# A relational layer of a graph network: products for every node and gathered sums, in place of masks and scatters

## The chip, the core and the metric

The kernel runs on one core of one Trainium2 chip. The core has a matrix engine (TensorE, "PE" in the profile; its weight loads are "PEld"), a vector engine (DVE), a scalar engine (ACT), GpSimd (POOL) and SyncE (SP), which here only issues transfers, and it moves data between the chip's memory (DRAM) and its own SBUF with 16 DMA engines. The metric is the time of one execution on the device in microseconds, from the first to the last instruction and a little around it; less is better.

## The reference, cut to what matters

Four graph layers run one after the other over 50,000 nodes of 128 floats and 50,000 edges `src -> dst`, sorted by `dst`. Each normalises the state `x`, clips it at zero and adds its result to `x`. The change is in the last one, which has eight relations:

```python
h = jnp.maximum(_layernorm(x, axis=-1), 0.0)
hr = jnp.einsum('nd,rdo->rno', h, weight)          # weight is 8 x 128 x 128
msg = hr[edge_type, src]                           # one row for each edge
agg = jax.ops.segment_sum(msg, dst, num_segments=num_entities)
x = x + jax.nn.relu(agg + h @ self_loop_weight + bias)
```

Node `dst` of an edge is drawn as 50000 u² with u uniform, so the nodes with low numbers receive most edges. Everything is float32.

## The kernel before, in words

**Stages.** The program is a row of stages with a barrier between them: `setup`, `route`, `enter`, `attend` (layer 0), `weigh` (layer 1), `norm` (layer 2, first part), `close` (layer 2, second part) and `relate` (layer 3). Each stage's tiles carry its name as a prefix. Between stages the node tables lie in DRAM. A group is 512 nodes (or 512 edges), laid out as 128 partitions times 4; there are 98 groups of either kind, and they are walked from the last to the first.

**The merge path.** `attend`, `weigh`, `norm` and `close` sum messages with the class `Merge`. Edges sorted by `dst` and nodes are cut into tiles of 128, and the path through both has 784 steps, taken in 98 slices of 8. For each tile of 128 edges POOL issues one indirect gather into a ring of 64 tiles (`gathers`, L1400); a gather may run ahead only as far as slots of the ring are free, and it is POOL that counts them as landed. DVE builds a 0/1 matrix for each step (`pick`, L1431, four steps in one instruction), and PE multiplies it with a tile of the ring into a bank of PSUM (`sums`, L1471). How many slices must be done before a group of nodes is complete is read from a table (`pace`). When the group's slices are done PE clears the bank that it will need three groups later (L1476), which signals that the group's sum is complete.

**`close` before.** In `close` ACT scales the bank by one over the degree (`scaled_sums`, L1783), DVE adds the stored other part of the state (L2276), takes the mean and variance (L1754, L1757) and, once in four groups, the inverse root. The new state goes out as rows of 130 floats: 128 of `x`, then the scale and the shift of the next layer's normalisation. TensorE has nothing to do but the merge: `tensor_start(te, apart=False)` makes it read the next slice's route inside the slice loop.

**`relate` before.** The class `Layer` walks the edges in groups of 512 and the nodes beside them, at a pace given by `need`. For a group of edges POOL gathers four tiles of state rows (L738), ACT normalises them (L830), PE turns them (`pt`, L869), ACT moves that to `ehT` (L838), DVE makes eight masked copies `mk`, one for each relation (L781), and PE multiplies each with its relation's matrix into one bank `pm` (L875). DVE then sums along runs of equal `dst` with a scan (L793), PE turns the result back (`pr`, L850), ACT moves it to `row` (L842), and POOL scatters four tiles of rows into the table `sums` (L750), where only the first edge of a run has a valid place. For a group of nodes SP loads state and sums, ACT normalises, PE turns (`phT`, L1078) and multiplies with the self-loop matrix (`pv`, L2329), and DVE adds and stores. The table `sums` was filled with zeros in `enter` by SP (L501).

The list of DMA issues on SP (one queue, served in order on all 16 DMA engines) and the order in which each engine meets its steps are written out by hand in the `body` functions: `t.at(k)` is the work on the group that is `k` groups behind the newest.

## Time and profile before

| | us |
|---|---|
| median of 3 runs | 5637.46 (5637.37 to 5644.8) |
| profiled execution, its own time | 5645.72 |
| its span | 5644.0 |
| TensorE busy | 4248.0 (75%), mean granted clock 0.854 |
| DVE busy | 3464.8 (61%) |
| POOL busy | 3489.3 (62%) |
| ACT busy | 2394.0 (42%) |
| bytes moved | 783.04 MB, 139 GB/s over the span |

The stages stand one behind the other in the span: `setup` and `route` from 0 to 122, `enter` to about 632, `attend` to about 2024 with the barriers on both sides, `weigh` to 2790, `norm` to 3834, `close` to 4456 and `relate` to the end. Since a barrier parts them, what a change is worth is the sum of what it does to each stage's length, and the busy shares over the whole span say little. The granted clock is TensorE's: 1.00 stands for 2.4 GHz, and a value of 0.5 for 1.2 GHz; a value between is a mixture of the two over the stretch.

### The profile page before, as it was taken

What the parts mean: (1) busy time and instruction counts of PE and PEld (TensorE: products, weight loads), DVE (VectorE), ACT (ScalarE), POOL (GpSimd) and SP (SyncE); (2) the same over time, 40 slices, a digit from 0 to 9 for tenths busy, and PEclk for the clock granted to TensorE, in tenths of its full rate; (3) what the DMA queues carried; (4) which work ended last, traced back from release to release, by engine and by line L of the source; (5) the groups of instructions that cost most, each with busy time, mean ns of one, the idle gap of its engine ahead of it and who ended that gap; (6) DMA issues with size and microseconds to landing.
All of it is one profiled execution on the core that took longest, in us unless ns stands there. A gap on an engine that the chain in (4) does not pass through costs nothing. (4 is left out here: it accounts for less than half of the span.)

```text
span 5644.0 us, 104606 instructions
## 1 busy us (share of the span) xinstructions
PE 4248.0 (75%) x20702; PEld 3012.5 (53%) x20703; DVE 3464.8 (61%) x11450; ACT 2394.0 (42%) x5908; POOL 3489.3 (62%) x3294
## 2 busy tenths in 40 slices
PE   1899488777777436666599999995566688888887
PEld 0888455444545225555466777764455444444444
DVE  3999257676776268787623333335666567777776
ACT  0999345555555234444333333321221143444433
POOL 2777588756788826346552223446557677777776
PEclk9999798787877558888899999997667799999998
DMA  3999446655555335555454444435666344444445
GB/s 66 313 328 331 138 105 154 146 134 137 141 134 129 83 92 160 143 156 146 133 136 122 128 123 126 129 104 123 132 128 129 76 115 122 122 118 116 118 111 102
DMA packets 949405, 783.04 MB, mean 139 GB/s; under 512 B 86768, under 2 KB 805645, under 8 KB 948974
## 3 DMA queue, kind: packets, MB, share of 16 engines
q1 hardware_dynamic: 795038, 568.31, 35.3%
q0 software_dynamic: 139104, 197.12, 16.4%
q10 hardware_dynamic: 14832, 13.51, 1.2%
q14 instruction: 362, 2.97, 0.2%
q8 instruction: 69, 1.13, 0.1%
HBM read 430.30 MB, written 359.82 MB: 140 GB/s over the span
## 5 line engine op out<-in xcount | busy, mean ns | idle before, releaser
L875 PE MATMUL relate_pm<-relate_mk,const_Wrel 128*128 128x512 f32 x1616 | 757.4, 624 | 80.3 <-DVE relate_mk L781 80.3
L1400 POOL DMA_INDIRECT norm_ring<-t_h,const_gidx x391 | 386.2, 988 | 628.9 <-PE norm_sums L1471 466.9
L1581 POOL DMA_INDIRECT attend_ring<-t_nodeq,const_qidx x392 | 626.8, 1599 | 119.5 <-issue 119.2
L1400 POOL DMA_INDIRECT weigh_ring<-t_h,const_gidx x391 | 383.2, 980 | 385.1 <-PE weigh_sums L1471 171.7
L738 POOL DMA_INDIRECT relate_got<-t_state,relate_gi x416 | 478.3, 1150 | 146.5 <-issue 123.7
L1400 POOL DMA_INDIRECT close_ring<-t_mix,const_gidx x391 | 398.8, 1020 | 267.3 <-issue 105.8
L875 PEld LDWEIGHTS relate_pm<-relate_mk,const_Wrel 128*128 128x128 f32 x1616 | 316.8, 202 | 451.7 <-issue 300.2
L1565 POOL DMA_INDIRECT attend_ring<-t_node,const_gidx x392 | 403.4, 1029 | 235.9 <-issue 112.2
L781 DVE SCALAR_TENSOR_TENSOR relate_mk<-relate_marks,relate_ehT 128x512 f32<-128x512 uint8 x808 | 500.4, 687 | 61.1 <-ACT relate_ehT L838 42.5
L750 POOL DMA_INDIRECT t_sums<-relate_row,relate_si x392 | 437.8, 1117 | 123.1 <-issue 118.6
L1471 PE MATMUL close_sums<-close_ring,close_pick 128*128 x1568 | 314.5, 382 | 165.9 <-DVE close_pick L1431 118.8
L1682 PE MATMUL attend_sums<-attend_ring,attend_pick 128*128 x1568 | 429.2, 423 | 0.2
L1471 PE MATMUL weigh_sums<-weigh_ring,weigh_pick 128*128 x1568 | 261.3, 334 | 216.1 <-DVE weigh_pick L1427 169.9
L830 ACT ACTIVATE relate_act<-relate_got 128x128 f32<-128x128 f32 x412 | 169.8, 482 | 559.6 <-DMA relate_got<-t_state,relate_gi 556.0
L2150 DVE COPY norm_agT<-norm_pT 128x512 f32<-128x512 f32 x98 | 67.8, 691 | 546.8 <-PE norm_pT L1747 543.9
L1471 PEld LDWEIGHTS close_sums<-close_ring,close_pick 128*128 128x128 f32 x1568 | 290.6, 286 | 201.9 <-issue 201.9
L1682 PEld LDWEIGHTS attend_sums<-attend_ring,attend_pick 128*128 128x128 f32 x1568 | 346.1, 272 | 42.4 <-issue 0.5
L2216 PE MATMUL norm_po<-const_W,norm_fT 128*128 128x256 f32 x1568 | 356.0, 380 | 13.0 <-ACT norm_fT L2181 7.0
L1471 PEld LDWEIGHTS weigh_sums<-weigh_ring,weigh_pick 128*128 128x128 f32 x1568 | 239.7, 240 | 234.4 <-issue 233.2
L2181 ACT ACTIVATE norm_fT<-norm_pf,const_bns 128x512 f32<-128x512 f32 x196 | 152.6, 778 | 489.4 <-PE norm_pf L2194 486.9
L2216 PEld LDWEIGHTS norm_po<-const_W,norm_fT 128*128 128x128 f32 x1568 | 295.9, 190 | 102.2 <-issue 54.1
L1680 PE MATMUL attend_degrees<-const_one,attend_pick 128*128 128x1 bf16 x784 | 150.1, 191 | 241.2 <-DVE attend_pick L1431 234.8
(297 smaller groups left out, 10013.4 us busy)
## 6 DMA issues: line engine op xcount, KB each, us to landing
t_node<-enter_hp SPq DMA_DIRECT2D x97, 512.0 KB
t_state<-close_xo SPq DMA_DIRECT2D x97, 260.0 KB
relate_x<-t_state SPq DMA_DIRECT2D x97, 260.0 KB
t_sums<-const_zeros SPq DMA_DIRECT2D x97, 258.0 KB
relate_ag<-t_sums SPq DMA_DIRECT2D x97, 258.0 KB
enter_x<-in_x_dram SPq DMA_DIRECT2D x97, 256.0 KB
t_xb<-enter_xb SPq DMA_DIRECT2D x97, 256.0 KB, 3.4
t_nodeq<-enter_hq SPq DMA_DIRECT2D x97, 256.0 KB
```

Of the source, the lines that this page charges most:

```text
L738: pl.indirect_dma_start(out=self.got[:, g.slot, q], out_offset=None, in_=self.s[self.table][:, :], in_offset=bass.IndirectOffsetOnAxis(ap= ...
L750: pl.indirect_dma_start(out=self.s["sums"][:, :], out_offset=bass.IndirectOffsetOnAxis(ap=self.si[:, g.slot, q:q + 1], axis=0), in_=self.r ...
L781: dve.scalar_tensor_tensor(self.mk[:, r % self.MK], self.marks[:, g.slot, 1, :], float(r), self.hT[:, g.half], ALU.is_equal, ALU.mult).the ...
L830: last = act.activation(self.act[:, g.half, q], self.got[:, g.slot, q, 0:D], ACT.Relu, bias=self.got[:, g.slot, q, D + 1:D + 2], scale=sel ...
L875: te.matmul(self.pm[g.half % len(self.pm)][:, :], self.c["Wrel"][:, r, :], self.mk[:, r % self.MK], start=r == 0, stop=r == self.R - 1).th ...
L1400: pl.indirect_dma_start(out=self.ring[:, (t % RING) * D:(t % RING + 1) * D], out_offset=None, in_=self.table[:, :], in_offset=bass.Indirec ...
L1471: last = te.matmul(self.sums[:, bass.ds(out, P)], self.pick[:, k], self.ring[:, bass.ds(row, D)], start=False, stop=False, skip_group_chec ...
L1565: pl.indirect_dma_start(out=self.ring[:, (t % RING) * 2 * D:(t % RING + 1) * 2 * D], out_offset=None, in_=self.table[:, :], in_offset=bass ...
L1581: pl.indirect_dma_start(out=self.ring[:, (t % RING) * 2 * D + D:(t % RING + 1) * 2 * D], out_offset=None, in_=self.side_table[:, :], in_of ...
L1682: last = te.matmul(self.sums[:, bass.ds(out, P)], self.pick[:, k], self.ring[:, bass.ds(row * 2, D)], start=False, stop=False, skip_group_ ...
L2181: act.activation(fT[:, g.slot(2), k], pf[:, :], ACT.Relu, bias=c["bns"][:, 2 + k:3 + k], scale=c["bns"][:, k:k + 1]).then_inc(f_done, 1)
L2216: last = te.matmul(po[:, q * 2 * D:(q + 1) * 2 * D], fT[:, g.slot(2), k, q * P:(q + 1) * P], c["W2"][:, k, :], start=k == 0, stop=k == 1)
```

## The change

`relate` no longer computes eight masked products for each edge. Instead:

- `close` computes, for each of the 98 groups of nodes, all eight relations' rows `hr` of every node. ACT normalises and clips (`h`), PE turns (`pT`), DVE moves that to `hT`, and PE makes eight products of 128x128 with 128x512 into three banks `pr`, from which ACT copies each to `hr`. SP stores `hr` (2 MB a group, in runs of 4 KB), the turned `hT` (256 KB a group) and the state `x3` (256 KB a group, rows of 512 bytes). The pipeline of the stage is 8 groups deep and was 5, and the route is read apart from the slice loop.
- `relate` is a `Merge` stage like `close` was: POOL gathers from the table `hr` by 8 * source + relation (`ridx`), PE adds with the same 0/1 matrices, then adds to the same bank four self-loop products and one product that spreads the bias (one row of ones with the bias four times). DVE clips, adds `x3` and writes `o`. ACT has no work.
- `setup` loses two of its six edge lists (`prev`, `nxt`), both scans, the carry, the marks and the `need` table, and gains `ridx`. `enter` loses the 98 stores of zeros. The loops of `attend` and `close` are unrolled once less at their start.

```diff
@@ setup
-            n = edge_list(sp, dst, a["dst"]) + edge_list(sp, prev, a["dst"], -1)
-            n += edge_list(sp, nxt, a["dst"], 1) + edge_list(sp, srci, a["src"])
-            n += edge_list(sp, typi, a["edge_type_8"]) + edge_list(sp, ew, a["edge_weight"])
+            edge_list(sp, dst, a["dst"])
+            edge_list(sp, srci, a["src"])
+            edge_list(sp, typi, a["edge_type_8"])
+            edge_list(sp, ew, a["edge_weight"])
+            step(dve.scalar_tensor_tensor(rel[:, :], src[:, :], 8.0, rel[:, :], ALU.mult, ALU.add))
@@ enter
-                    z = nodes(s["sums"], g)
-                    sp.dma_start(z, c["zeros"][0:g.parts]).then_inc(cleared, 16)
@@ close, sync
-                for g in t.four(1, 2):
-                    sp.wait_ge(nb_done, g.turn(4) + 1)
-                    xo_stored.store(sp, s["state0"], xo, g, XW)
+                if g := t.at(2):
+                    done(sp, x_done, g)
+                    xo_stored.store(sp, s["x3"], xo, g)
+                if g := t.at(7):
+                    done(sp, hT_done, g)
+                    sp.dma_start(across(s["h3T"], g), hT[:, g.slot(4)]).then_inc(hT_stored[g.slot(4)], 16)
+                if g := t.at(8):
+                    sp.wait_ge(piece_moved, g.n * 8 + 8)
+                    hr_stored.store(sp, by_node, hr, g, 8 * D)
@@ close, vector
+                if g := t.at(6):
+                    done(dve, ht_done, g)
+                    g.emptied(dve, hT_stored)
+                    ahead(dve, piece_done, Block(g.n * 8 + 7, 0, 0), 32)
+                    dve.tensor_copy(hT[:, g.slot(4)], pT[:, :]).then_inc(hT_done, 1)
@@ close, scalar (behind the scaled sums of t.at(0))
+                if g := t.at(7):
+                    hr_stored.drained(act, g)
+                    for j in range(8):
+                        act.wait_ge(piece_done, g.n * 8 + (j + 1))
+                        act.activation(hr[:, g.slot(4), j // 2, (j % 2) * 4 * D:(j % 2 + 1) * 4 * D], pr[j % 3][:, :],
+                                       ACT.Copy).then_inc(piece_moved, 1)
+                if g := t.at(5):
+                    act.wait_ge(nb_done, g.turn(4) + 1)
+                    ahead(act, ht_done, g, 4)
+                    for q in range(Q):
+                        at = g.slot(4) * Q + q
+                        last = act.activation(h[:, g.slot(4), q], xo[:, g.slot(8), q], ACT.Relu,
+                                              bias=nb[:, g.slot(8) // 4, at:at + 1], scale=rs[:, g.slot(8) // 4, at:at + 1])
+                    last.then_inc(h_done, 1)
@@ close, tensor
+                if g := t.at(6):
+                    done(te, h_done, g)
+                    ahead(te, hT_done, g, 1)
+                    turned(te, pT, h, g.slot(4), c).then_inc(ht_done, 1)
+                if g := t.at(7):
+                    done(te, hT_done, g)
+                    for j in range(8):
+                        before = j - 2 if j >= 3 else (-1, 0, -2)[j]
+                        if not (isinstance(g.n, int) and g.n * 8 + before < 1):
+                            te.wait_ge(piece_moved, g.n * 8 + before)
+                        te.matmul(pr[j % 3][:, :], hT[:, g.slot(4), (j // 2) * P:(j // 2 + 1) * P],
+                                  c["Wrel"][:, (j % 2) * 4:(j % 2 + 1) * 4, :].rearrange("p r w -> p (r w)"),
+                                  start=True, stop=True).then_inc(piece_done, 1)
@@ relate (new body; the class Layer is gone)
+        m = Merge(ph, c, s["hr"], index="ridx")
...
+                    dve.scalar_tensor_tensor(o[:, g.slot(4)], q4(m.bank(g)), 0.0, x[:, g.slot(4)],
+                                             ALU.max, ALU.add).then_inc(m.agg_moved, 1)
...
+                    until(g)
+                    g.filled(te, hT_loaded)
+                    for q in range(Q):
+                        te.matmul(m.bank(g)[:, q * P:(q + 1) * P], hT[:, g.slot(4), q * P:(q + 1) * P], c["Wself"][:, :],
+                                  start=False, stop=False, skip_group_check=True)
+                    te.matmul(m.bank(g), c["ones"][:, :], c["b3s4"][:, :, :].rearrange("p q w -> p (q w)"),
+                              start=False, stop=False, skip_group_check=True)
+                    if not (isinstance(g.n, int) and g.n == 0):
+                        te.wait_ge(m.agg_moved, g.n)
+                    m.clear(te, Block(g.n + 3, g.i, g.k + 3)).then_inc(m.agg_done, 1)
```

How the order on the engines moves is seen at three places. The first is TensorE's in the middle of `close`, from the last merge product of a slice to the next group. Before, the slice loop ends with reading the route (`const_routes`), then the bank is cleared:

```order
L1471 MATMUL close_sums<-close_ring,close_pick 128x128
L1460 ISA
L1471 MATMUL close_sums<-close_ring,close_pick 128x128
L1509 ISA
L1447 ISA
L1447 TENSOR_LOAD const_routes
L1448 REGISTER_ALU
L1507 UNCONDITIONAL_BRANCH
L1476 MATMUL close_sums<-const_blank 128x512
L1519 TENSOR_LOAD const_pace
```

And now, where the clear (`const_blank`) is followed by the turning of another group's `h` and by the eight products, and the route for the next slice is read behind them:

```order
L894 ISA
L905 MATMUL close_sums<-close_ring,close_pick 128x128
L943 ISA
L945 COMPARE_AND_BRANCH
L946 ISA
L881 REGISTER_ALU
L881 TENSOR_LOAD const_routes
L882 REGISTER_ALU
L945 UNCONDITIONAL_BRANCH
L910 MATMUL close_sums<-const_blank 128x512
L1181 MATMUL close_pT<-const_ident,close_h 128x128 x4
L1795 MATMUL close_pr<-const_Wrel,close_hT 128x512 x8
```

Between two slices' merge products there stood only a clear and reads of tables; now four transposes and eight wide products stand there.

The second place is ACT's in `close`. Before, a group is four scaled copies (L1783), and nothing else:

```order
L1783 ACTIVATE close_ag<-close_sums,const_rdt 128x128
L100 REGISTER_ALU
L1783 ISA
L1783 ACTIVATE close_ag<-close_sums,const_rdt 128x128
L1783 ISA
```

And now, from the last two of the eight copies `hr` of one group over the normalising of another to the first scaled sum (L1217) of the next:

```order
L1764 REGISTER_ALU
L1765 ACTIVATE close_hr<-close_pr 128x512
L1764 REGISTER_ALU
L1765 ACTIVATE close_hr<-close_pr 128x512
L1772 ACTIVATE close_h<-close_xo,close_nb,close_rs 128x128 x4
L91 REGISTER_ALU
L1217 ISA
L1217 ACTIVATE close_ag<-close_sums,const_rdt 128x128
```

The four instructions that make `h` stand behind the eight copies, and ahead of the next group's scaled sums.

The third is TensorE's in `relate`. Before, in the loop over groups, behind the last masked product (L875):

```order
L875 MATMUL relate_pm<-relate_mk,const_Wrel 128x512
L2329 MATMUL relate_pv<-const_Wself,relate_hT 128x128 x4
L100 REGISTER_ALU
L1078 MATMUL relate_phT<-const_ident,relate_h 128x128 x4
L850 MATMUL relate_pr<-const_ident,relate_run 128x128 x4
L100 REGISTER_ALU
L869 MATMUL relate_pt<-const_ident,relate_act 128x128 x4
L874 ISA
L875 MATMUL relate_pm<-relate_mk,const_Wrel 128x512
```

And now, from the last merge product of a slice over the self-loop products (L1863), the bias (L1865) and the clear to the next slice:

```order
L905 MATMUL relate_sums<-relate_ring,relate_pick 128x128
L943 ISA
L881 ISA
L881 TENSOR_LOAD const_routes
L882 REGISTER_ALU
L941 UNCONDITIONAL_BRANCH
L1863 MATMUL relate_sums<-const_Wself,relate_hT 128x128 x4
L1865 MATMUL relate_sums<-const_b3s,const_ones 128x512
L910 MATMUL relate_sums<-const_blank 128x512
L953 TENSOR_LOAD const_pace
L941 UNCONDITIONAL_BRANCH
```

The eight masked products and two of the three sets of transposes are gone, the third set (`phT`) too, and the route is read inside the slice loop, as it was in `close` before.

## Rows read from the trace of the kernel before

**Rows 1.** Stretches by stage: `weigh`, `norm`, `close`, `relate`.

```profile
core 0: us, PE busy (x) PEld busy (x) DVE busy (x) ACT busy (x) POOL busy (x), PEclk, DMA share, GB/s
...
2024.00:2790.00 766.00, 458.86 (x2852) 394.59 (x2850) 590.72 (x2376) 337.86 (x957) 383.24 (x391) 0.81 0.52 144
2790.00:3834.00 1044.00, 1001.71 (x4806) 717.56 (x4807) 327.26 (x493) 358.43 (x786) 386.21 (x391) 0.99 0.46 124
3834.00:4456.00 622.00, 361.38 (x1669) 299.98 (x1667) 381.14 (x1404) 111.72 (x392) 398.84 (x391) 0.68 0.62 125
4456.00:5644.00 1188.00, 985.37 (x3596) 552.76 (x3596) 844.37 (x1509) 471.04 (x1103) 916.07 (x808) 0.90 0.44 113
```

**Rows 2.** Instruction groups of `close`: count, busy us, mean ns, idle before.

```profile
L1400 POOL DMA_INDIRECT close_ring<-t_mix,const_gidx x391 | 398.8, 1020 | 267.3 <-issue 105.8 <-PE close_sums L1471 89.8 <-POOLq L137 63.4
...
L1471 PE MATMUL close_sums<-close_ring,close_pick 128*128 x1568 | 314.5, 382 | 165.9 <-DVE close_pick L1431 118.8 <-POOLq L1405 24.2 <-issue 14.4
...
L1783 ACT ACTIVATE close_ag<-close_sums,const_rdt 128x128 f32<-128x128 f32 x392 | 111.7, 368 | 503.8 <-PE close_sums L1476 503.8
```

**Rows 3.** TensorE in order of time in `relate`: start, duration.

```profile
4807.57 7.03 PE L875 MATMUL relate_pm<-relate_mk,const_Wrel 128*128 128x512 f32 x16
4814.44 1.05 PE L2329 MATMUL relate_pv<-const_Wself,relate_hT 128*128 128x128 f32 x8
4815.33 0.60 PE L1078 MATMUL relate_phT<-const_ident,relate_h 128*128 128x128 f32 x4
```

**Rows 4.** TensorE in order of time in `norm`, same columns.

```profile
3228.83 1.95 PE L1471 MATMUL norm_sums<-norm_ring,norm_pick 128*128 x16
3230.71 0.39 PE L1476 MATMUL norm_sums<-const_blank 1*128 1x512 bf16 x1
3231.03 0.66 PE L1747 MATMUL norm_pT<-const_ident,norm_h 128*128 128x128 f32 x4
3231.52 1.02 PE L2193 MATMUL norm_pf<-norm_agT,const_W1l 128*128 128x512 f32 x2
```

**Rows 5.** ACT's groups that resemble the new ones.

```profile
L2061 ACT ACTIVATE weigh_h<-weigh_xo,weigh_nb,weigh_rs 128x128 f32<-128x128 f32 x392 | 161.8, 507 | 4.8 <-DVE weigh_nb L1777 4.8
...
L2171 ACT ACTIVATE norm_hT<-norm_pT 128x512 f32<-128x512 f32 x98 | 58.5, 597 | 122.7 <-PE norm_pT L1747 122.7
```

**Rows 6.** DMA queue q1 from 240 to 480 (`enter`): packets, MB, share.

```profile
q1 hardware_dynamic: 36036, 78.84, 92.9%
```

**Rows 7.** The same queue from 3000 to 3600 (`norm`).

```profile
q1 hardware_dynamic: 126720, 62.93, 38.2%
```

**Rows 8.** The gathers' queue q0 from 4000 to 4300 (`close`).

```profile
q0 software_dynamic: 5158, 10.58, 15.3%
```

**Rows 9.** TensorE in order of time in `close`, steps without a long wait.

```profile
4116.49 3.58 PE L1471 MATMUL close_sums<-close_ring,close_pick 128*128 x16 [0.49 <-issue]
4120.10 0.39 PE L1476 MATMUL close_sums<-const_blank 1*128 1x512 bf16 x1
4121.19 2.05 PE L1471 MATMUL close_sums<-close_ring,close_pick 128*128 x16 [0.70 <-DVE close_pick L1431]
4124.78 0.39 PE L1476 MATMUL close_sums<-const_blank 1*128 1x512 bf16 x1 [1.55 <-issue]
```

**Rows 10.** The same, a step behind a long wait.

```profile
4224.31 3.78 PE L1471 MATMUL close_sums<-close_ring,close_pick 128*128 x16 [3.40 <-DVE close_pick L1431]
4229.56 0.60 PE L1476 MATMUL close_sums<-const_blank 1*128 1x512 bf16 x1 [1.47 <-issue]
```

**Rows 11.** A stretch of `enter`, columns as in the first group.

```profile
400.00:500.00 100.00, 91.93 (x753) 84.46 (x752) 90.39 (x438) 99.73 (x231) 76.11 (x105) 1.00 0.93 329
```

**Rows 12.** SP's issues and DVE's first step in `setup`, in time.

```profile
6.76 8.03 SPq L292 DMA_DIRECT2D setup_nxt<-in_dst_dram  x1
...
38.92 0.36 SPq L306 DMA_DIRECT2D const_W<-in_L_gnn_W_dram  x1
...
48.43 0.69 DVE L364 TENSOR_TENSOR setup_same<-setup_dst,setup_nxt 98x512 f32<-98x512 int32 x1 [43.87 <-DMA setup_ew<-in_edge_weight_dram]
```

671 lines of the change are left out of this document (106 added, 565 removed).

## The prediction

> **What bounds the kernel now.** I read the busy table by stages first, since barriers part them, then the groups of instructions of the two stages that change, then their time lines and the DMA queues.
>
> The change rebuilds the last two stages: `close` lasts 622 us and `relate` 1188 us [rows 1]. `close` saturates nothing: TensorE is busy 361 of 622 us at a mean granted clock of 0.68, POOL 399, DVE 381 [rows 2, 1]. The reader is to see there that PE waits 118.8 us for the 0/1 matrices and POOL 89.8 us for free slots of the ring: a chain with much air on each engine. `relate` is near TensorE's limit: 985 of 1188 us busy at 0.90 [rows 1]. Its eight masked products take 6.87 us at full clock, from 4807.57 to 4814.44, so 0.86 us for one product of 128x128 with 128x512 [rows 3]. POOL is nearly full as well, 916 us, since it gathers and scatters.
>
> **The change part by part: `close`.** The same 784 wide products do not vanish, they move: 98 groups times 8, where `relate` had 808. TensorE's step for one group in `close` becomes, all at full clock: one slice of merge products 1.88 us and the clear 0.32 us (the first three starts of [rows 4]), four transposes 0.49 us (the last two starts there), eight wide products 6.87 us [rows 3]. That is 9.56 us, times 98 = 937 us. I take full clock because `norm`, which had 1002 of 1044 us busy, ran at 0.99 [rows 1].
>
> To this come waits. ACT makes `h` behind the last of the eight copies: 0.60 us for the copy and 4 x 0.41 us (161.8 / 392) for `h` [rows 5], so the transposes can start about 2.3 us after the last wide product. Products and clear cover 2.2 us of it, so nearly nothing shows in a group with a slice. A group without one waits about 2 us. At the sparse end of the node list a group is 4 node tiles and 2 edge tiles, 6 steps of the path against 8 in a slice, so roughly a dozen of 98 have none: 25 us, and 15 us for small hand-offs. The first seven steps have no wide products and go at the old stage's pace of 6.3 us (622 / 98), which is 7 x (6.3 - 2.2) = 29 us more; the last seven have no merge products and show the 2.3 us, 16 us; the last 2 MB store and the barrier take about 14 us. Sum: 937 + 40 + 29 + 16 + 14 = 1036, call it 1040 us.
>
> ACT needs 784 x 0.60 + 162 + 112 = 744 us [rows 5, 2], DVE its 381 plus 98 copies of at most 0.7 us, 450 us; both fit. Three banks suffice: bank to bank there are 3 x 0.86 us, and product plus copy take 1.5.
>
> **The DMA engines come close.** The stage now moves 204.8 MB of `hr`, 25.7 of `hT`, 25.6 each of `x3`, the loaded part and the gathers, 307 MB. Runs of 2 KB and more moved 78.84 MB in 92.9% of 240 us, 354 GB/s of busy time [rows 6]; runs of 512 bytes 62.93 MB in 38.2% of 600 us, 275 GB/s [rows 7]; gathers 10.58 MB in 15.3% of 300 us, 230 GB/s [rows 8]. So 230.5 / 0.354 + 51.2 / 0.275 + 25.6 / 0.230 = 651 + 186 + 111 = 948 us of all 16 engines, 91% of 1040. `enter` held 93% for hundreds of microseconds while ACT, not DMA, was its limit [rows 6, 11]. I therefore leave the stage to TensorE, narrowly. Bounds for the cost of the stores: the waits of nothing (DMA hidden) below, and above, if 4 KB runs moved no faster than 512-byte runs, 307 / 0.27 + 45 us of empty start = 1180 us.
>
> The Trainium skill bears on this ("DMA: Bandwidth & Descriptors", section Bandwidth): it gives 341 GB/s for a transfer of 1 MB and 425 GB/s for 16 MB. An estimate from that page for `hr`'s 2 MB stores is 480 to 600 us where the row gives 579. By the page the stage would be TensorE's with more room.
>
> **`relate`.** Gone are masks, scans, scatters and 985 us of TensorE work. What stays is what `close` was, with more on PE and less elsewhere. From the start of a slice's products to the clear `close` needs 3.6 us whether the products run at the low level (3.58, then no gap) or the high one (2.05, then 1.55 of "issue", in which the sequencer reads the route) [rows 9]; behind a long wait it needs 5.25 us [rows 10]. Since the route is still read inside the loop, the 1.55 stays. New behind it are four self-loop products, 0.89 us from start to start [rows 3], and the bias, one wide product of 0.86 us; then the clear, 0.32. At full clock the step is 3.6 + 2.07 = 5.7 us. DVE has only its two matrices (1.4 us) and one operation of 0.7, so the 118.8 us of waits for `close_pick` go. The clock is the open term: `close` at 58% busy was granted 0.68, `weigh` at 60% 0.81, `relate` before at 83% 0.90 [rows 1]. With about 70% busy I take 0.82, which makes the last part 2.5 us and leaves 0.3 to 0.4 for steps behind a wait: 6.4 us. Times 98 = 627, and 17 us for the start and the last groups, which need several slices each: 645 us. From below it is bounded by POOL: 391 gathers at 1.02 + 0.27 us of issue [rows 2] = 505, with the start and end 540 us.
>
> **`enter` and `setup`.** The 98 stores of zeros cost nothing now: ACT is busy 99.73 of 100 us beside them [rows 11]. If ACT were not the limit they would give back at most 25 MB / 0.354, 70 us; nothing says so. In `setup` each edge list holds SP's issue for about 8 us from the third on (8.03) [rows 12]. Two lists fewer bring the weights' loads, which start at 38.92, forward by 16 us, and the steps behind them lose the scans and the `need` table, some 4 us: 20 us. The shorter unrolled starts of `attend` and `close` move no work: nothing, 5 us either way.
>
> **The sum.** The profiled execution took 5645.72 us, 8 us above the median of the runs, 5637.46. 5645.7 - 20 + (1040 - 622) - (1188 - 645) = 5501; less the 8 us, 5493, rounded to 5490 us, 2.6% faster.
>
> **The rivals.**
> - *The DMA engines set `close`'s pace.* For it: 91% wanted on average, with a start of some 45 us in which no `hr` flows, so 95% after it. Against: the 4 KB runs should be the best of the kinds. At 93% of 16 engines 948 us become 1020, plus 45 and hand-offs, 1100 us: 5550.
> - *The other side: the stores cost more, and the kernel is slower.* One mechanism: the 205 MB are written at a lower rate than `enter` shows, SP's single queue backs up, ACT waits for a slot of `hr` (`hr_stored`), PE for ACT. It decides when `close` exceeds 1040 + 147 = 1187 us, that is below 265 GB/s over the stage, about what 512-byte runs do [rows 7] and a fifth under the 329 GB/s of `enter` [rows 11]. Price at 1250 us: 5700.
> - *TensorE stays on the low level in most of `relate`.* Then the step is 3.8 plus half of 1.5 of gap, plus 3.1 to 3.5 for self-loop and bias: 7.6 us, 745 + 17 = 760 us: 5605. For it: the gap of 1.55 us in every step, and `close`'s 0.68. Against: no wait of 3 us is left. The Trainium skill ("TensorE: Matmul & The Clock Gate", Part 1) says that the throttled state is the default and that activity releases it. By that rule, too, the busier step speaks for a higher clock than `close` had.
> - *POOL's gathers set `relate`'s pace*, 540 us: 5385. For it: POOL is the only engine that cannot shrink. Against: PE's own step is longer than the 5.2 us of four gathers.
>
> **How the numbers follow.** My forecast has 0.50, DMA-bound `close` 0.15, slow clock 0.14, gather-bound `relate` 0.11, the slower side 0.10. The forecast's own range is 5440 to 5540. Taking in the neighbours on both sides and leaving out the last and half of the gather case gives 5400 to 5605. About 0.2% (11 us) is what a measurement of this kernel tells from no change. Faster 0.86, same 0.04 (part of the slower mechanism near its threshold), slower 0.10.
>
> **What the changed profile would show.** Right: `close` near 1040 us with PE over 90% busy at 0.97 or more and a DMA share near 0.9; PE's waits in it small and for ACT's `h`; `relate` near 645 us, PE's largest idle "issue" ahead of the self-loop products, POOL busy 400 us; `enter` unchanged in length; `setup` 20 us shorter. Wrong: ACT's `hr` waiting for the store of `hr` (DMA-bound), a clock under 0.75 in `relate`, POOL in `relate` without waits for PE (gather-bound), or waits for `relate_pick` as large as those of `close_pick`.

## The result, and the profile after

The changed kernel took 5582.7 us (median of 4 runs, 5549.48 to 5586.17) beside 5641.13 us of the kernel before in the same sitting (4 runs): ratio 0.9881, 95% interval 0.9841 to 0.9921. It is 1.2% faster, and the interval lies clear of no change; 2.6% were forecast. Two repetitions gave 0.9866 (0.9848 to 0.9884) and, in five rounds, 0.9881 (0.9863 to 0.9899).

Stretches of the profiled execution (5586.17 us), cut like [rows 1]: first two lines `setup` with `route`, and `enter`; then `attend`, `norm`, `close`, `relate`. Columns: from:to, length, busy time of PE, PEld, DVE, ACT, POOL (with instructions), granted clock, DMA share, GB/s.

```profile
0.00:102.00 102.00, 8.56 (x32) 5.69 (x33) 25.08 (x76) 0.02 (x1) 17.98 (x33) 1.00 0.37 41
102.00:612.00 510.00, 437.72 (x3528) 402.70 (x3528) 429.50 (x2061) 471.06 (x1079) 355.88 (x490) 0.97 0.68 251
612.00:2018.00 1406.00, 992.22 (x4214) 638.56 (x4214) 860.46 (x3507) 644.71 (x1594) 1030.21 (x784) 0.76 0.52 123
...
2785.00:3827.00 1042.00, 1000.59 (x4805) 716.49 (x4805) 327.26 (x492) 358.44 (x784) 385.31 (x391) 0.99 0.44 124
3827.00:5019.00 1192.00, 1008.69 (x3630) 547.90 (x3631) 437.73 (x1502) 729.05 (x1568) 385.75 (x391) 0.95 0.74 258
5019.00:5584.00 565.00, 485.25 (x2649) 364.37 (x2649) 201.44 (x295) 0.00 (x0) 389.56 (x391) 0.88 0.63 182
```

`close` is 152 us over the forecast of 1040, `relate` 80 us under that of 645; the other stages are as forecast, but for 14 us more in `attend`. 5501 + 152 - 80 + 14 = 5587, the profiled time. So two misses of opposite sign partly cancel: with `relate` at the forecast 645 us the changed kernel would stand near 5660 us, slower than the one before.

Groups of instructions of `close` on PE and ACT (busy us, mean ns | idle before, what ended it), which answer to [rows 2]:

```profile
L1795 PE MATMUL close_pr<-const_Wrel,close_hT 128*128 128x512 f32 x1568 | 706.2, 604 | 0.0
L1765 ACT ACTIVATE close_hr<-close_pr 128x512 f32<-128x512 f32 x784 | 468.3, 597 | 230.0 <-PE close_pr L1795 228.9
L905 PE MATMUL close_sums<-close_ring,close_pick 128*128 x1568 | 221.3, 299 | 138.4 <-issue 117.0 <-POOLq L839 14.4 <-DVE close_pick L865 7.0
```

No copy waits for a store of `hr`, only for PE, and PE's largest wait is 117.0 us of "issue" ahead of the merge products: it waits for nothing that a semaphore tells. PE's time line in the middle of `close` shows it, beside [rows 9] (start, length, ..., in brackets the idle time before):

```profile
4208.34 2.05 PE L905 MATMUL close_sums<-close_ring,close_pick 128*128 x16 [0.81 <-issue]
4210.32 0.39 PE L910 MATMUL close_sums<-const_blank 1*128 1x512 bf16 x1
4210.64 0.66 PE L1181 MATMUL close_pT<-const_ident,close_h 128*128 128x128 f32 x4
4211.13 7.03 PE L1795 MATMUL close_pr<-const_Wrel,close_hT 128*128 128x512 f32 x16
4218.99 2.05 PE L905 MATMUL close_sums<-close_ring,close_pick 128*128 x16 [0.83 <-issue]
```

The step is 10.65 us, not 9.56. Where a group needs a second slice, the route is read inside the slice loop, with only 2 us of products ahead of it, and PE stands far longer; the products behind the stand run at the low level of the clock, 1.2 GHz (3.78 us, not 2.05):

```profile
4745.29 2.05 PE L905 MATMUL close_sums<-close_ring,close_pick 128*128 x16 [0.84 <-issue]
4753.04 3.78 PE L905 MATMUL close_sums<-close_ring,close_pick 128*128 x16 [5.71 <-issue]
```

And `relate`, slice to slice, 4.80 us at full clock where 6.4 were forecast on the mean:

```profile
5218.37 2.05 PE L905 MATMUL relate_sums<-relate_ring,relate_pick 128*128 x16
5220.82 1.16 PE L1863 MATMUL relate_sums<-const_Wself,relate_hT 128*128 128x128 f32 x8 [0.40 <-issue]
5221.90 1.12 PE L1865 MATMUL relate_sums<-const_b3s,const_ones 1*128 1x512 f32 x2
5222.87 0.37 PE L910 MATMUL relate_sums<-const_blank 1*128 1x512 bf16 x1
5223.17 2.05 PE L905 MATMUL relate_sums<-relate_ring,relate_pick 128*128 x16
```

### The profile page after: what moved, and what is told of

Read it like the earlier page. It is cut to its first block and busy times, and to the rows that moved or that the text cites. A ratio compares the mean times of both kernels' runs of the same rounds, so it can differ in the third digit from the quotient of the medians.

```text
span 5584.2 us, 104588 instructions
## 1 busy us (share of the span) xinstructions
PE 4391.5 (79%) x21706; PEld 3070.5 (55%) x21707; DVE 2870.6 (51%) x10305; ACT 2541.7 (46%) x5981; POOL 2946.7 (53%) x2871
## 3 DMA queue, kind: packets, MB, share of 16 engines
q0 software_dynamic: 125760, 180.64, 14.4%
## 5 line engine op out<-in xcount | busy, mean ns | idle before, releaser
L834 POOL DMA_INDIRECT close_ring<-t_mix,const_gidx x391 | 385.8, 987 | 732.4 <-PE close_sums L905 548.7
L1795 PE MATMUL close_pr<-const_Wrel,close_hT 128*128 128x512 f32 x1568 | 706.2, 604 | 0.0
L1765 ACT ACTIVATE close_hr<-close_pr 128x512 f32<-128x512 f32 x784 | 468.3, 597 | 230.0 <-PE close_pr L1795 228.9
L834 POOL DMA_INDIRECT relate_ring<-t_hr,const_ridx x391 | 389.6, 996 | 300.8 <-ACTq L125 137.8
L1795 PEld LDWEIGHTS close_pr<-const_Wrel,close_hT 128*128 128x128 f32 x1568 | 297.1, 195 | 339.6 <-issue 333.5
L1751 DVE COPY close_hT<-close_pT 128x512 f32<-128x512 f32 x98 | 67.8, 692 | 514.6 <-PE close_pT L1181 514.6
L905 PE MATMUL close_sums<-close_ring,close_pick 128*128 x1568 | 221.3, 299 | 138.4 <-issue 117.0
L905 PEld LDWEIGHTS close_sums<-close_ring,close_pick 128*128 128x128 f32 x1568 | 202.0, 209 | 208.8 <-issue 208.8
L1217 ACT ACTIVATE weigh_ag<-weigh_sums,const_rdt 128x128 f32<-128x128 f32 x392 | 112.1, 369 | 398.9 <-PE weigh_sums L910 398.8
```

The costliest lines, as they stand in the source:

```text
L834: pl.indirect_dma_start(out=self.ring[:, (t % RING) * D:(t % RING + 1) * D], out_offset=None, in_=self.table[:, :], in_offset=bass.Indirec ...
L905: last = te.matmul(self.sums[:, bass.ds(out, P)], self.pick[:, k], self.ring[:, bass.ds(row, D)], start=False, stop=False, skip_group_chec ...
L1217: last = act.activation(out[:, k, q], m.bank(g)[:, q * D:(q + 1) * D], ACT.Copy, scale=c["rdt"][:, bass.ds(g.tile + q, 1)])
L1765: act.activation(hr[:, g.slot(4), j // 2, (j % 2) * 4 * D:(j % 2 + 1) * 4 * D], pr[j % 3][:, :], ACT.Copy).then_inc(piece_moved, 1)
L1795: te.matmul(pr[j % 3][:, :], hT[:, g.slot(4), (j // 2) * P:(j // 2 + 1) * P], c["Wrel"][:, (j % 2) * 4:(j % 2 + 1) * 4, :].rearrange("p r ...
```

## The experiments

Behind each step of `close` stands `prepare`: TensorE reads the route (17 values, into 17 registers) and `pace` (one value) from SBUF. Both are instructions of the sequencer, the part of an engine that issues its work. The first theory was that this read costs the 0.83 us. Lengths of `close` below run from its first merge product to that of `relate`: 1192.3 us in the changed kernel, 1183.6 in its first repetition.

**The changed kernel again, the read moved, the store removed, ACT's order.** The four ran on one chip.

> The changed kernel itself, as the yardstick for the three beside it. close again 1185 to 1200 us, relate 555 to 585 us, whole 5550 to 5590 us. All theories alike; it shows how far the stages wander from run to run.

Measured 5569.71 us, ratio 0.9866.

```diff
@@ close, tensor: e1_route_early (ahead of t.at(7), the wide products)
+                if g := t.at(0):
+                    prepare(g)
...
-                if g := t.at(0):
-                    prepare(g)
```

> close reads the next route and pace (prepare) ahead of the eight wide products and not behind them. Sequencer theory: the gap of 0.8 to 1.0 us ahead of each slice's merge products goes, some 90 times, so close falls by 75 to 95 us to about 1105 us, TensorE's idle time before close_sums from 138 to under 50 us. DMA theory (the stores of hr set the pace): close stays within 10 us of 1192 and the gap turns into a wait of ACT for the store. Clock theory (the step is long because TensorE is granted 0.95 and not 1.00): less than 20 us.

Measured 6154.77 us, ratio 1.0903 (1.0882 to 1.0924); `close` 1772 us. The opposite of what was expected, and the most telling miss. PE's time line:

```profile
4407.52 1.95 PE L905 MATMUL close_sums<-close_ring,close_pick 128*128 x16
4409.40 0.39 PE L910 MATMUL close_sums<-const_blank 1*128 1x512 bf16 x1
4409.90 0.66 PE L1181 MATMUL close_pT<-const_ident,close_h 128*128 128x128 f32 x4
4416.66 10.01 PE L1797 MATMUL close_pr<-const_Wrel,close_hT 128*128 128x512 f32 x16 [6.11 <-issue]
```

The stand (the time in which PE waits for nothing but the issue) has moved with the read and has grown to 6.1 us; in the steps shown nothing stands ahead of the merge products. So the read makes the stand, but its price depends on where it lies.

```diff
@@ close, sync: e2_no_hr_store
-                    hr_stored.store(sp, by_node, hr, g, 8 * D)
+                    sp.sem_inc(hr_free, 1)
...
@@ relate
-        m = Merge(ph, c, s["hr"], index="ridx")
+        m = Merge(ph, c, s["x3"], index="gidx")
```

> Leaves out the 2 MB stores of hr in close, and relate gathers rows of x3 by source in their place, so the output lacks the relations' rows; everything else is as in the changed kernel. DMA theory: close falls by 80 us or more. Sequencer theory: close stays at 1185 to 1195 us, since DMA was busy only 0.8 of the steady part and no engine waited for a store; relate within 10 us of 565.

Measured 5538.56 us, 0.9815 (0.9794 to 0.9836); `close` 1155 us. The 205 MB cost about 30 us of `close` (28 to 37, beside the changed kernel and its first repetition): less than the 80 of the DMA theory, more than the nothing of the sequencer theory. The issue ahead of the merge products fell from 117.0 to 73.6 us and its longest from 5.8 to 2.0 us; the stand of an ordinary step stayed at 0.6 to 1.3 us.

> ACT makes h ahead of the eight copies of hr, not behind them. Hand-off theory: the waits of TensorE for close_h (25 us in all, 2.2 us in each of the last six groups and 1.2 us in ten groups without a slice) go; but the first copy starts 1.6 us later, which three banks just about cover, so close falls by 15 to 25 us. If the copies' delay is not covered, wide products 3 and 4 wait some 0.5 us in each group and close rises by 30 to 50 us. The sequencer theory has no stake: the gap of 0.8 to 1.0 us stays.

ACT's blocks `t.at(5)` and `t.at(7)` changed places. Measured 5576.77 us, 0.9885 (0.9865 to 0.9904), no gain. The waits of PE for `h` went, but the first copies stood behind `h`: 15.5 us of PE and 117 us of its weight loads waited for `close_hr`.

**Is it the traffic or the sequencer?** Both edits together, and three others.

> The route and the number of slices are read ahead of the eight wide products of close, as in the run before that became 586 us longer, and hr is not stored (relate gathers x3 by source instead, so the output lacks the relations' products). That run showed PE standing 5.8 to 6.1 us ahead of the wide products in every step. Theory A, the two reads are slow because 205 MB of stores share the DMA engines and SBUF with them: without the stores the stand shrinks to about 2 us, as the stand before a repeated slice did (5.7 to 2.0), close takes about 1155 + 98 x 1.5 = 1300 us or less, the kernel 5700. Theory B, the reads and the jump around them cost TensorE's sequencer some 6 us whatever the traffic: close stays near 1750 us, the kernel about 6130. In between (a stand of 3.5 to 5 us) both have a share.

Measured 5781.32 us, 1.0239 (1.0222 to 1.0257); `close` 1388 us. The time line:

```profile
4402.24 0.66 PE L1181 MATMUL close_pT<-const_ident,close_h 128*128 128x128 f32 x4
4405.12 8.66 PE L1795 MATMUL close_pr<-const_Wrel,close_hT 128*128 128x512 f32 x16 [2.23 <-issue]
```

The stand of the same read is 1.9 to 2.2 us without the stores, 5.8 to 6.1 with them. Theory A had the stand right, but not the length: 1300 us or less for `close`, 5700 for the kernel.

```diff
@@ close, tensor: e13_pace_ahead (ahead of the wide products; behind them only the route)
+                if g := t.at(0):
+                    prepare(g, route=False)
```

> Of the two reads at the end of each step of close, the one of the number of slices moves up, behind the four transposes; the one of the route stays behind the eight wide products. Theory: from the start of the wide products to the products of the next slice the sequencer needs 7.7 us (6.87 + 0.83 visible), of which each read is about half. Then the route alone hides behind the wide products (the 0.83 us of issue before close_sums goes, 117 us in all to under 40), and the other read hides behind products, clear and transposes (2.9 us): close about 1110 us, the kernel 75 us faster than the changed one, ratio to before about 0.974. Rival: nearly all of the cost is not the reads but a fixed stand that any read brings wherever it is placed, so there are now two stands instead of one: close longer by 98 x 3 us or more, the kernel 5850. Second rival: the number of slices costs nothing and the route all: no change, 5570.

Measured 5604.39 us, 0.9925 (0.9907 to 0.9942). Two small stands (0.3 to 0.5 us ahead of the wide products, 0.44 behind) in place of 0.83: neither theory's size, and no gain. The read of `pace` alone, which took 0.30 us in the changed kernel, takes 0.97 in its new place (medians of its own records).

> relate without its four self-loop products and its bias product (so that the output lacks both). The prediction took the read of the route (1.55 us behind the products) and 2.07 us of new TensorE work as one behind the other. Theory now, from the profile after: the read runs beside the new products, so of 1.55 us only 0.40 stood. Then taking the products away opens the gap again, to 1.3 to 1.6 us of issue, and the step shrinks from 4.8 by less than 1 us, to about 4.0 to 5.2 (4 gathers, POOL): relate 520 to 560 us, the kernel 10 to 45 us faster than the changed one. Rival, the gap is fixed and additive as predicted: the step shrinks by 2 us until the gathers hold it: relate about 510 us or below, with the gathers of POOL as what PE waits for.

Measured 5546.61 us, 0.9829 (0.9812 to 0.9845); `relate` 531.5 us from its first product to the end, against 558.4, at a clock of 0.71 instead of 0.88.

```profile
5221.70 2.05 PE L905 MATMUL relate_sums<-relate_ring,relate_pick 128*128 x16 [0.63 <-DVE relate_pick L865]
5225.73 0.37 PE L910 MATMUL relate_sums<-const_blank 1*128 1x512 bf16 x1 [1.99 <-issue]
```

PE lost 139 us of work (485 to 346 busy) and the stage only 27 to 35: the gap opened again (86.7 us of issue ahead of the clear), the clock fell, and steps waited for gathers (48.5 us). The trace also shows when the read starts: without the new products 1.5 us after the slice's first product (5223.2 against 5221.70), as before the change (4122.7 against 4121.19 in [rows 9]), but with them 0.3 us after it (5218.7 against 5218.37), since the sequencer runs ahead while PE works off the group before. So the new products hide the read of the next slice and do not add to it.

```diff
@@ close, sync: e7_hr_twice
                     hr_stored.store(sp, by_node, hr, g, 8 * D)
+                    hr_stored.store(sp, by_other, hr, g, 8 * D)
```

> close stores each group's hr twice, the second time into a table of its own that nobody reads: 512 MB instead of 307 in the stage. By the sum of the prediction hr needs 579 us of all 16 engines for once and the rest 300 to 370: together 1527 us, or 1640 with the empty start and a full queue. Theory A (the DMA engines have that room and then bound it, and the rates of the prediction hold): close 1530 to 1700 us, the kernel 5920 to 6090, DMA share over 0.93, ACT waiting for the store. Theory B (a single queue of stores is slower than that, so the stage was nearer its bound than it showed): close over 1900 us. Theory C (stores are faster): close under 1450.

Measured 5859.57 us, 1.0380 (1.0360 to 1.0399). `close` by itself:

```profile
3816.00:5291.00 1475.00, 1092.72 (x3632) 620.69 (x3629) 438.70 (x1504) 729.47 (x1568) 384.75 (x392) 0.87 0.91 347
```

The stage lies between the ranges of theories A and C. The 512 MB moved at 347 GB/s. Even so no copy waited for a store; PE had 268.3 us of issue ahead of the merge products, in stands of 0.6 to 6.2 us. With no, one and two stores this is 73.6, 117.0 and 268.3 us: here the traffic reached TensorE through its reads, before it reached any wait for a store.

**What a value costs.**

```diff
@@ e14_eight_paces: tensor_start(te, many=8) in close
-            te.reg_load(pace, self.c["pace"][0:1, bass.ds(g.n + 1, 1)])
+            if g.slot(many) == many - 1:
+                te.reg_load(paces, self.c["pace"][0:1, bass.ds(g.n + 1, many)])
```

> In close TensorE reads the numbers of slices of eight groups in one read, in every eighth step, instead of one number in every step. Theory: every read adds a fixed part of about 0.4 us that no queued work hides (0.83 us of issue behind two reads, 0.44 behind one in the run with the number of slices read ahead). Then the issue before close_sums falls from 0.83 to about 0.44 us in seven of eight steps and nothing new stands elsewhere: 98 x 7/8 x 0.39 = 33 us, close about 1155 us, the kernel 5540, ratio to before about 0.981. Rival: the 0.44 was left because the shorter wait came from the longer step, not from the fewer reads: no difference to the changed kernel, 5575. Repeated slices keep their stand of 5.7 us in both.

Measured 5591.49 us, 0.9903 (0.9882 to 0.9923); the stand is 0.3 to 0.85 us in most steps, together 108.2 us against 117.0: no gain. The step that reads eight values has a stand of 1.6 to 2.2 us, but it is also the last of the loop's eight steps, where the changed kernel has 1.27 to 1.36 us.

> The same in weigh, norm and relate too. In relate the read of the number of slices stands directly ahead of the next products, in norm behind eight wide ones, in weigh behind little. Theory of a fixed part for each read: relate and weigh shorter by up to 98 x 7/8 x 0.4 = 34 us each where TensorE sets the step, but relate is held by four gathers (1.0 + 0.3 us each, 505 us and the start), so 10 to 20 us there; weigh is held by DVE and ACT as well, 0 to 10; norm's step already follows its products without a stand, 0. Together 5505 to 5530, ratio 0.975 to 0.980. Rival: as in the run before, nothing: 5575.

Measured 5579.67 us, 0.9879 (0.9854 to 0.9905): nothing.

> close reads the route twice, one read right behind the other, behind the eight wide products. Theory A, reads follow each other in TensorE's sequencer, each takes 3 to 6 us under the stores, and the wide products cover only the first: the stand before close_sums grows from 0.83 by 3 us or more, close 1480 us or more, the kernel over 5870. Theory B, what takes long is hidden behind the products that are queued, and each read leaves 0.4 us: the stand is 1.2 to 1.3 us, close 1230, the kernel 5610.

`prepare(g)` stands twice, so `pace` is read twice as well, 18 values more. Measured 5862.62 us, 1.0394 (1.0369 to 1.0420); `close` 1476 us, near the number of theory A, with a stand of 3.05 to 3.31 us in the lines shown:

```profile
4215.16 7.33 PE L1795 MATMUL close_pr<-const_Wrel,close_hT 128*128 128x512 f32 x16
4225.55 3.39 PE L905 MATMUL close_sums<-close_ring,close_pick 128*128 x16 [3.05 <-issue]
```

The second pair of reads adds 2.2 to 2.5 us here. The longer stand costs a second time, for the products behind it take 3.4 to 3.8 us and not 2.05. But it is not theory A's mechanism: the trace records each read by itself (TENSOR_LOAD; count: shortest/median/longest ns, first and last start), and in this run the read of the route took 1.36 us on the median. The route and `pace` in the changed kernel's `close`, then `pace` of eight values in `e14_eight_paces`:

```profile
L881 PEldq TENSOR_LOAD <-const_routes x113: 1352/1365/5202, 3827.2 to 5019.0; - x113
L953 PEldq TENSOR_LOAD <-const_pace x97: 300/304/579, 3838.9 to 4911.2; - x97
L955 PEldq TENSOR_LOAD <-const_pace x12: 592/597/603, 3877.2 to 4882.9; - x12
```

One value takes 0.30 us, eight take 0.60, seventeen 1.36. So a read does have a fixed part, some 0.26 us by the first two. In `e14_eight_paces` the saving shows where the read of the route keeps its 1.36 us (a stand of 0.46 us at 4243.9), but its median there is 1.57 us, and in the four steps behind that one, where it took 1.58 to 1.67, the stand is 0.64 to 0.74: read sooner, it comes nearer to the store of `hr`, which the next runs look at.

> enter stores 98 blocks of zeros again, as before the change (25 MB). The prediction put them at nothing, since ACT is busy 99.7 of 100 us there. Theory: enter stays at 510 us, no difference to the changed kernel, 5565 to 5585, with the DMA share of enter back at 0.9. Rival, the DMA engines had a share in enter's time: up to 70 us longer, 5640.

Measured 5597.61 us, 0.9915 (0.9895 to 0.9935). `enter` is 510 us again, now with a DMA share of 0.85, and the first merge product of `attend` starts at 672.7 us where without zeros it starts at 666 to 673. The stores of zeros cost nothing; the 0.3% by which this ratio lies above the other is in other stages (`attend` 1421 us, `close` 1197).

**Burst or mean.** The DMA shares of single microseconds in the changed kernel show when the read falls. These are the three around the end of the wide products at 4207.5 and the next two (columns as in the first table of the result):

```profile
4205.52:4206.49 0.97, 0.97 (x3) 0.38 (x2) 0.00 (x0) 0.66 (x2) 0.00 (x0) 1.00 1.15 357
4206.49:4207.46 0.97, 0.97 (x3) 0.19 (x1) 0.00 (x0) 0.60 (x1) 0.00 (x0) 1.00 0.55 209
4207.46:4208.43 0.97, 0.16 (x2) 0.10 (x1) 0.00 (x0) 0.87 (x2) 0.00 (x0) 1.00 0.00 0
4208.43:4209.40 0.97, 0.97 (x9) 0.97 (x10) 0.00 (x0) 0.97 (x4) 0.00 (x0) 1.00 0.17 72
4209.40:4210.37 0.97, 0.97 (x10) 0.85 (x9) 0.00 (x0) 0.29 (x1) 0.00 (x0) 1.00 1.03 418
```

All 16 engines are full for some 8 us of each step and nearly idle for the rest, and in the changed kernel the read (4205.87 to 4207.24 here) happens to lie at the burst's end. If it is the burst that holds a read, moving the store alone must move the stand.

```diff
@@ close, sync: e18_store_late; e17_early_store_late is e1_route_early with this edit
-                    sp.wait_ge(piece_moved, g.n * 8 + 8)
+                    last = isinstance(g.n, int) and g.n == NG - 1
+                    sp.wait_ge(piece_moved, g.n * 8 + (8 if last else 9))
```

> Both reads stand ahead of the eight wide products, as in the run that took 6155 us, but the 2 MB store of hr is issued one wide product later: not when the group's eighth copy is done, but when the first copy of the next group is. Theory, TensorE's read of the route waits for the end of the burst of DMA traffic that the store starts (DMA share 1.0 for 7.5 us from the end of the wide products; the stand of 6.1 us ended 1 us before the burst did): now the read falls into the quiet stretch, the stand ahead of the wide products falls from 6.1 to 2 to 2.5 us, as without stores, and the step from 18.7 to about 13: close about 1400 us, the kernel 5780 to 5850. Rival, the stores slow the reads by their mean traffic, wherever they lie: the stand stays at 5 to 6 us, the kernel about 6150.

Measured 5743.48 us, 1.0171 (1.0151 to 1.0190), 411 us less than with the store in its old place and 37 under the range expected; `close` 1342.5 us. In most steps the read shows no more (24 stands of issue are left, of up to 3.3 us); what is left is a wait of the wide products for DVE:

```profile
4216.71 0.66 PE L1181 MATMUL close_pT<-const_ident,close_h 128*128 128x128 f32 x4
4218.98 7.13 PE L1798 MATMUL close_pr<-const_Wrel,close_hT 128*128 128x512 f32 x16 [1.62 <-DVE close_hT L1752]
```

> The changed kernel with the same later store. Now the burst begins about 1.7 us into the wide products and ends 1 to 2 us behind them, over the reads of the route. Theory of the burst: the stand before close_sums grows from 0.83 to 2 to 4 us in most steps, close 1300 to 1450 us, the kernel 5690 to 5840, while the stand of 5.7 us before a repeated slice shrinks to 2 to 3. Rival, mean traffic: no difference, 5575.

Measured 5976.66 us, 1.0577 (1.0559 to 1.0595); `close` 1590 us. One edit of one wait on SP, the same bytes and work, and the kernel is 400 us slower. The stand, and the windows in which it lies:

```profile
4199.58 5.31 PE L1796 MATMUL close_pr<-const_Wrel,close_hT 128*128 128x512 f32 x12
4208.81 3.38 PE L905 MATMUL close_sums<-close_ring,close_pick 128*128 x16 [3.91 <-issue]
```

```profile
4206.00:4207.00 1.00, 0.00 (x0) 0.00 (x0) 0.00 (x0) 1.00 (x3) 0.00 (x0) 1.00 0.97 301
4207.00:4208.00 1.00, 0.00 (x0) 0.00 (x0) 0.00 (x0) 0.06 (x1) 0.00 (x0) 1.00 1.16 369
4208.00:4209.00 1.00, 0.19 (x1) 0.20 (x2) 0.00 (x0) 0.00 (x0) 0.00 (x0) 0.61 0.43 166
4209.00:4210.00 1.00, 1.00 (x5) 1.00 (x6) 0.00 (x0) 0.00 (x0) 0.00 (x0) 0.50 0.00 0
```

PE resumes as the burst ends, and the clock has fallen to half by then. The loss is 140 us over the range expected: the burst begins 2.8 us into the wide products, not 1.7, and most steps pay 3.6 to 4.8 us and the low clock behind it.

The records of the read of the route in `close` say the same without the stand: without the stores (`e12_early_no_store`), ahead of the wide products (`e1_route_early`) and with the later store (`e18_store_late`):

```profile
L881 PEldq TENSOR_LOAD <-const_routes x113: 1353/1741/2019, 3820.0 to 5208.2; - x113
L881 PEldq TENSOR_LOAD <-const_routes x113: 1355/5285/5581, 3815.4 to 5587.1; - x113
L881 PEldq TENSOR_LOAD <-const_routes x112: 1351/4417/5357, 3822.1 to 5404.2; - x112
```

They also narrow the cause. It is the 2 MB store of `hr` that holds the read for microseconds, not full engines as such (the other transfers alone make it 1.74 us). In the changed kernel the read at 4205.87 takes its usual 1.37 us with the engines 91% busy, for the store's last 4 KB packet came 1 us before it began, and what fills the engines are the other transfers of the step, in packets of 512 bytes and 2 KB. In `e1_route_early` 77 of 101 reads end within 0.5 us of the store's last 4 KB packet, while all 16 engines stay full for about 2 us more; in `e18_store_late` 80 end 0.9 to 1.7 us behind it. In `e7_hr_twice`, where the engines stay full from one step to the next, a read that started at 4214.1 took 5.4 us and ended 2.4 us behind the last 4 KB packet, with the engines full on for 10 us: it does not wait for the burst to end. The longest read of any `close` took 6.0 us, in that run.

**What helps.**

```diff
@@ close, tensor: e20_route_halves (in the loop over the wide products)
+                        if j == 5 and (now := t.at(0)):
+                            prepare(now, 0)
```

> In close the 17 values of the route are read in two parts: eight behind the sixth wide product, nine and the number of slices behind the eighth. Theory: a value costs TensorE's sequencer about 0.14 us (8 values more: 1.2 us, 17 more: 2.3 us) and it is only some 1.5 us ahead of TensorE, since a product is not issued before the copy of the one but one before it is done. So each half (1.1 and 1.4 us) fits under the products already issued: the stand of 0.83 falls to 0.1 to 0.3 us, close 1120 to 1150 us, the kernel 5510 to 5545, faster than both. Rival, the burst: the first half is read before the burst's end (it ends 0.5 us ahead of the wide products' end) and holds back the seventh and eighth product: a new stand of 0.3 to 1 us among them, no gain or a loss, 5575 to 5650.

Measured 5589.73 us, 0.9886 (0.9869 to 0.9902): no gain, as the rival said. The 0.83 became 0.4 and 0.4, one ahead of the seventh product: the first half, eight values, now lies in the store of `hr` and takes 1.86 us on the median and not 0.60.

```diff
@@ close: e19_turn_behind (DEPTH 9; copies, the store of hT and that of hr one step later)
@@ tensor
                 if g := t.at(0):
                     m.tensor_block(te, until, g)
-                if g := t.at(6):
-                    done(te, h_done, g)
-                    ahead(te, hT_done, g, 1)
-                    turned(te, pT, h, g.slot(4), c).then_inc(ht_done, 1)
-                if g := t.at(7):
+                if g := t.at(8):
                     done(te, hT_done, g)
...
+                if g := t.at(6):
+                    done(te, h_done, g)
+                    ahead(te, hT_done, g, 1)
+                    turned(te, pT, h, g.slot(4), c).then_inc(ht_done, 1)
                 if g := t.at(0):
                     prepare(g)
@@ vector (the copy of the turned h goes from the end of the step to right behind the matrices)
+                if g := t.at(7):
+                    done(dve, ht_done, g)
```

> In close the four transposes move from ahead of the wide products to behind them, still ahead of the reads, and what follows from them is one step later. The same work on every engine. Theory: the reads get 0.5 us more cover (four transposes that wait for nothing), so the stand of 0.83 falls to 0.3 to 0.5 us: close 30 to 50 us shorter, less 10 us for one more step at the end: the kernel 5540 to 5560. Rival, the reads end with the burst and not by their own length: the burst begins behind the last copy as before, so the reads, now 0.5 us later, fall into its start and take 5 us in some or all steps: close over 1400 us, the kernel over 5780.

Measured 5540.06 us, 0.9798 (0.9782 to 0.9815); `close` 1149 us. Then once more beside the changed kernel, five rounds on one chip:

> The changed kernel once more, beside the version with the transposes behind the wide products, on the same chip: to compare the two in more rounds. Both of its ratios so far were 0.987 and 0.988; expected 0.985 to 0.990 of before.

> The version of close with the four transposes behind the wide products once more. If the gain of 0.7% over the changed kernel was its own, the ratio is 0.977 to 0.983 again and close ends within 1140 to 1155 us; if it came of the chip or the build, the two ratios meet within 0.3%.

Measured 5582.72 us (0.9881) and 5535.75 us, 0.9804 (0.9790 to 0.9817); `close` 1189 and 1148 us. This version beats both kernels, by 0.8% and 2.0%. But only in small part for the reason given. From PE's time line in `e19_turn_behind`:

```profile
4202.36 0.60 PE L1181 MATMUL close_pT<-const_ident,close_h 128*128 128x128 f32 x4
4203.96 2.05 PE L905 MATMUL close_sums<-close_ring,close_pick 128*128 x16 [0.99 <-issue]
4206.06 0.38 PE L910 MATMUL close_sums<-const_blank 1*128 1x512 bf16 x1
4206.37 7.13 PE L1791 MATMUL close_pr<-const_Wrel,close_hT 128*128 128x512 f32 x16
```

The issue ahead of the merge products is still 110.3 us (117.0 in the changed kernel), and 103.6 in the repetition (113.3 beside it): many stands fell from 0.83 to about 0.6 us, but the ones at the end of the loop's eight steps rose from 1.3 us to between 1.6 and 2.6. Gone in both runs are the 26.4 us that `close_pT` waited for ACT's `h`, about half of them in the last six groups (2.22 us each). With 7 to 10 us of issue this is 33 to 36 of the 41 to 43 us by which the stage is shorter. The rest is smaller waits, for POOL among them (14.4 to 3.2 us in the first pair, 17.9 to 13.0 in the second).

## Why the prediction was right or wrong

The direction was right, and so was it that TensorE keeps `close`; the size was not, and the direction rests in part on luck, since the miss in `relate` made up for half of the one in `close`. Point by point:

- **`close`, the step: the term that failed.** "That is 9.56 us, times 98 = 937 us" leaves out of the step the read of the route that stands in it too; I charged it only in `relate` and put it at nothing here without a reason. PE's busy time was 1008.7 us, 72 more: 37 us in the merge products (221.3 against 98 x 1.88), of which a part runs at the low level behind a stand, and 33 in the wide products (706.2 against 98 x 6.87), of which some 16 are an overlap of the records (eight products last 7.03 us by them, and 6.87 from start to start). The idle time of 183 us has 117.0 of issue where none was forecast; the other waits were 66 us and not 99. 72 + 117 - 33 = 156 us, against the 152 missed. The runs show in its place: the route and `pace` take 1.36 and 0.30 us, and from the start of the read (4205.87) to the next product (4208.34) it is 2.5 us, of which products already issued hide 1.7 and 0.81 stands; under the 2 MB store of `hr` the read of the route alone takes up to 5.6 us (`e1_route_early`).
- **The price of the stores.** I asked only whether 205 MB fit into the stage. They do: the DMA share of 0.74 over 1192 us is 882 us of 16 engines, forecast 948, and `e7_hr_twice` moved 512 MB in 1475 us. The slower side that I gave (ACT waits for a slot of `hr`) did not appear even with twice the bytes. But the stores do cost, 30 us where the store lies now and 435 us (`e18_store_late`, 1590 against 1155 us) where it lies badly, along a path that was no rival of mine. The stage did pass the 1187 us that I named as the point of no gain, by another mechanism.
- **Smaller terms of `close`.** ACT was busy 729 us (forecast 744), DVE 438 (450), the last six groups showed 2.22 us of `h` each (2.3), and the first wide product came 41 us after the first merge product (44). All right. The groups without a slice waited less than I charged: 17 waits in the whole stage, 26.4 us, the last six among them, against 25 + 16 us.
- **`relate`.** "Since the route is still read inside the loop, the 1.55 stays", and "the step is 3.6 + 2.07" made a sum of what runs side by side. The gap ahead of the self-loop products is 0.40 to 0.96 us in the lines seen and 49.9 us in the whole stage, about 0.5 a step, for the read now starts 1.2 us earlier beside the products (`e5_no_self`); that is 102 us less than 98 x 1.55. And the clock was 0.88, not 0.82. Its PE work is 485 us. The 985 us that I called gone held the self-loop products too, which stay. Four gathers take 5.2 us by my own figure, and the 4.8 us step lies under that, so gathers hold part of the stage (last three slices: 2.7 to 6.4 us for POOL each), but a small one: PE waits 19.4 us for POOL in all, POOL 48.5 for PE. The gather-bound rival, 540 us, was nearer (25 us off) than the forecast (80) by its number, not by its mechanism. `e5_no_self` shows it from the other side: without 139 us of work the stage gives back 27 to 35.
- **`setup`, `enter`, unrolling.** 20 us less: the first merge product of `attend` starts at 666.3 against 686.9 (at 666 to 673 in the other runs without zeros, so 14 to 21 us). The zeros cost nothing (`e4_zeros_back`). The 14 us in `attend` is within the scatter: from its first product to the first of `weigh` it took 1399 to 1432 us among all kernels with the changed stage, and 1406 in the one trace of the kernel before.
- **The clock.** `close` was granted 0.95 and not the 0.99 of `norm`, since it has stands that `norm` has not; the products behind the stand of 5.71 us ran at 1.2 GHz (3.78 us and not 2.05). Of the signs that I named for a right forecast of `close`, PE over 90% busy at 0.97 or more, a DMA share near 0.9 and waits for ACT's `h` all failed: 85%, 0.95, 0.74 and "issue".
- **The chances.** I gave "same 0.04 (part of the slower mechanism near its threshold)" and slower 0.10, which together exceed the 0.10 that this mechanism had; the cases with a gain add up to 0.90 and not 0.86.

## What to carry to other kernels

A read of registers from SBUF inside a loop is work of the sequencer with a price of its own (here 0.30 us for one value, 1.36 for seventeen), and a large store in flight can make it several times as long: put it where products are queued ahead of it and where no large store is in flight, and look at windows of a microsecond, not at the stage's mean share, to see where the burst lies. Look for the record of the read itself: it separates what the read costs from what else stands beside it, such as the end of a loop. When a stage has room on every engine by its sum, ask of each large transfer not only whether it fits but what small read it will lie across; moving one store from a group's eighth copy to the next group's first was worth 400 us here, in both directions. And when work is added beside a wait, decide from the order of issue whether it adds or hides; the sum of both is the upper bound only.

## What was not expected of the hardware

A read by TensorE's sequencer of 17 values from SBUF took 1.36 us away from large stores, and 5.3 us on the median where it lay under a 2 MB store (`e1_route_early`); it then ended about when the packets of that store did. The Trainium skill ("Runtime: NRT & Kernel Launch", section Instruction fetch mechanics) gives about 200 ns a register for loads of registers from DRAM; from SBUF the runs here show 80 ns (1.36 / 17) away from the store and about 310 (5.3 / 17) under it. The same section says that a taken branch whose target lies outside the two pages at hand forces a fetch of instructions. As a cause of the long stands this finds no support here: the instruction queues moved 32 packets in the 98 steps of the changed `close`, 33 where nearly every step has a long stand (`e1_route_early`, `e18_store_late`), 31 without the stores. In the changed kernel:

```profile
q8 instruction: 11, 0.18, 0.1%
q14 instruction: 21, 0.17, 0.0%
```

Why a read waits for the large store, and whether its 4 KB packets, its 2 MB or the reading of SBUF does it, no run here shows.
